# Expert tiles moved inside the image loop, with attention and router rewritten

### What is the reference?

```python
x = x + conv_ref(group_norm(x))        # linear attention, 8 heads of 16
#   q = (elu(wq x) + 1) / 4 ; k = elu(wk x) + 1 ; v = wv x
#   KV = sum_m k v^T per head ; out = (KV^T q) / max(q . sum_m k, 1e-6)
t = tokens(x)                          # 1024 tokens of 128 per image
u = layer_norm(t)
#   q, k, v = split(u @ W_qkv + b) ; q, k lose their mean over channels
#   k2 = k*k / (sum k*k + 1e-7), divided by its norm over tokens
#   q2 = q*q / (sum q*q + 1e-7), divided by its norm over channels
#   kv = sum_n k2 v^T ; attn = v + q2 @ kv / 32
t = t + attn @ W_out + b_out
u = layer_norm(t)                      # normed again inside the experts; 16384 tokens, 8 experts, the best 2 are used
#   logits = u @ Wr + br ; weights = softmax over the two largest
#   y_e = gelu((norm(u) * ln_g[e] + ln_b[e]) @ W1[e] + b1[e]) @ W2[e] + b2[e]   (hidden 512)
t = t + weighted sum of y_e over the two experts
```

### What was edited?

120 of the 135 expert tiles are computed inside the image loop: after each image from the second on, the tiles that the experts' regions already hold in full are found by a small table, and eight of them are computed in that turn, interleaved with the steps of the images. The other 15 (partly filled ones too) follow when all images are through. The up-weights of a tile, scaled and with their bias, are loaded from DRAM for each tile, and the down-weights are read where they stand; before, DVE copied both. The first block's exp and relu become a tanh on ACT and a reciprocal on DVE, from which elu + 1 is formed; keys and values of that block are now separate products. In the second block the query products come out already transposed, the values are not formed as such (their weights are multiplied with the output weights once at the start), and the router's logits come from extra columns of the same products instead of from transposed normed tokens. Argmax is done by comparisons on DVE. The order of steps on each engine is new. The core of the diff (left-out lines are marked):

```diff
 SLOTS = 256
 SUB = SLOTS // P
 REGION = TOKENS + SLOTS
-RING = 8
+PER = 8
+W_RING = 4
+STAGES = IMAGES - 1
 Y_RING = 4
 FFN_TILES = (2 * TOKENS + EXPERTS * (SLOTS - 1)) // SLOTS
-STEPS = TOKENS // SLOTS + 1
+LATE = FFN_TILES - PER * STAGES
 ROW = 132
-ARENA = 17408
+UP = HIDDEN + CHUNKS
+ARENA = 16552
+TRIPLE = [(0, 3), (3, 6), (6, 8)]
+WO = P + 2 * EXPERTS
+KO = P + EXPERTS
 PAD_DEST = 4 * TOKENS
 GN_EPS = LN_EPS = 1e-5
...
+            def load_tile(t, r, i, n):
+                e = sp.value_load(e_tab[0:1, ds(t, 1)], min_val=0, max_val=EXPERTS - 1)
+                if some(t - W_RING + 1):
+                    for half in range(2):
+                        sp.wait_ge(h_ready[half], t - W_RING + 1)
+                sp.dma_start(W1B[i % W_RING], w1_dram[:, ds(e, 1), :].rearrange("p o h -> p (o h)")
+                             ).then_inc(w1_in[i % W_RING], 16)
+                at = sp.value_load(row_tab[0:1, ds(t, 1)], min_val=0, max_val=EXPERTS * REGION)
+                if some(16 * SUB * r):
+                    sp.wait_ge(y_done[i], 16 * SUB * r)
+                sp.dma_start(XS[i][:, :, :], slots_dram[ds(at, SLOTS)].rearrange("(p j) r -> p j r", p=P)
+                             ).then_inc(xs_in[i], 16)
...
+            for n in range(1, IMAGES):
+                if n + AHEAD < IMAGES:
+                    load_image(n + AHEAD)
+                if n + AHEAD - 1 < IMAGES:
+                    load_tokens(n + AHEAD - 1)
+                if n == 1:
+                    sp.wait_ge(w1_stored, 16)
+                sp.wait_ge(tab_ready, n)
+                if n == 1:
+                    sp.wait_ge(xs_done[0], 16 * 2 * TILES)
+                sp.wait_ge(xs_done[n % 2], 16 * 2 * TILES * (n // 2 + 1))
+                for i in range(PER):
+                    load_tile(PER * (n - 1) + i, n - 1, i, n)
             for e in range(EXPERTS):
                 at = sp.value_load(tail_tab[0:1, e:e + 1], min_val=0, max_val=EXPERTS * REGION - SLOTS)
...
+            def key_or_value(name, j, a, signal, n):
+                pe.wait_ge(g_ready, n + 1)
+                for i in range(HALF):
+                    t = j * HALF + i
+                    last = mm(bank(name)[:, i * P:(i + 1) * P], G[:, t * P:(t + 1) * P], W["w0"][:, a:a + P])
+                last.then_inc(signal, 1)
...
-            def b_query_turned(n, h, p):
-                pe.wait_ge(q_scaled, n + 1)
-                pe.wait_ge(bkv_sb, 2 * n + 2)
-                for t in range(TILES):
-                    last = turn(PB[:, t * P:(t + 1) * P], Q2[:, t * P:(t + 1) * P])
-                last.then_inc(qt_psum, 1)
...
+            def keys(j, n):
+                pe.wait_ge(ut_ready[j], n + 1)
+                o = bank(f"bk{j}")
+                mm(o, onesb[0:3, :], k_bias3[0:3, :], stop=False)
+                for i in range(HALF):
+                    t = j * HALF + i
+                    last = mm(o[:, i * P:(i + 1) * P], UT[:, t * P:(t + 1) * P], wkc[:, P:2 * P], start=False,
+                              stop=(i == HALF - 1))
+                last.then_inc(bk_psum[j], 1)
+            def bq0(n, h, p):
+                pe.wait_ge(ut_ready[0], n + 1)
+                freed(pe, n, (ut_ready[1], 0), (rk_read, -1), (kv_bd, 0), (k_read[1], 0),
+                      (kvo_read, -1), (kn_sb, -1), (o1_read[2], -1), (q2_ready[0], -1))
+                mm(bank("bq0"), wkc[:, 0:P], UT[:, 0:512]).then_inc(bq_psum[0], 1)
+            def s2(n, h, p):
+                for t in range(HALF, TILES):
+                    last = mm(bank("s2")[:, 0:P + 1], K2[:, t, :], U[:, t, 0:P + 1], start=False,
+                              stop=(t == TILES - 1))
+                last.then_inc(s2_psum, 1)
+            def s2t(n, h, p):
+                pe.wait_ge(s2_sb, n + 1)
+                freed(pe, n, (o1_read[1], 0), (o1_read[0], 0), (k_read[0], 1),
+                      (at_read[0], 0), (q_read[1], 0), (o2_read[1], -1), (s2t_sb, -1))
+                turn(bank("s2t")[:, 0:P], S2[:, 0:P]).then_inc(s2t_psum, 1)
+            def kvo(n, h, p):
+                pe.wait_ge(s2t_sb, n + 1)
+                freed(pe, n, (kn_sb, 0), (o1_read[2], 0), (q2_ready[0], 0), (ut_ready[1], 0),
+                      (rk_read, -1), (kv_bd, 0), (k_read[1], 0), (kvo_read, -1))
+                mm(bank("kvo")[:, 0:KO], S2T, wo[:, 0:KO]).then_inc(kvo_psum, 1)
+            def q4sa(n, h, p):
+                pe.wait_ge(q4_ready, n + 1)
+                freed(pe, n, (v_sb[1], 1), (k2_ready[0], 0), (at_read[1], 0),
+                      (q_read[0], 0), (v_sb[0], 0), (o2_read[2], -1), (q4_sb, -1))
+                for t in range(HALF):
+                    mm(bank("q4s")[:, t:t + 1], Q4C[:, t * P:(t + 1) * P], one_col[:, 0:1])
+            def values_out(j, n):
+                pe.wait_ge(ut_ready[0], n + 1)
+                pe.wait_ge(ut_ready[1], n + 1)
+                a, b = TRIPLE[j]
+                o = bank(f"o1{j}")
+                mm(o[:, 0:(b - a) * WO], onesb[0:3, :], o_bias3[0:3, 0:(b - a) * WO], stop=False)
+                for t in range(a, b):
+                    last = mm(o[:, (t - a) * WO:(t - a + 1) * WO], UT[:, t * P:(t + 1) * P], wo[:, :], start=False,
+                              stop=(t == b - 1))
+                last.then_inc(o1_psum[j], 1)
+            def attention_out(j, n):
                 pe.wait_ge(kvo_ready, n + 1)
+                pe.wait_ge(q2_ready[0], n + 1)
+                if j:
+                    pe.wait_ge(q2_ready[1], n + 1)
+                a, b = TRIPLE[j]
+                for t in range(a, b):
+                    last = mm(bank(f"o2{j}")[:, (t - a) * (KO + 1):(t - a + 1) * (KO + 1)],
+                              Q2C[:, t * P:(t + 1) * P], KVO)
+                last.then_inc(o2_psum[j], 1)
...
-            def c_router(n, h, p):
-                pe.wait_ge(xnt, 2 * n + 2)
-                if some(n):
-                    pe.wait_ge(rk_sb, n)
-                for t in range(TILES):
-                    last = mm(PSC[:, t * EXPERTS:(t + 1) * EXPERTS], XNT[:, t * P:(t + 1) * P], W["wr"])
-                last.then_inc(lg_psum, 1)
...
+            def rows_in(t, r, i, o):
+                pe.wait_ge(xs_in[i], 16 * (r + 1))
+                for s in range(SUB):
+                    last = turn(o[:, s * P:(s + 1) * P], XS[i][:, s, 0:P])
+                last.then_inc(px, 1)
+            def up(t, r, i, half, o):
+                pe.wait_ge(xt_ready, t + 1)
+                pe.wait_ge(w1_in[i % W_RING], 16 * (2 * r + i // W_RING + 1))
+                if some(t):
+                    pe.wait_ge(h_ready[half], t)
+                for k in range(2):
+                    c = 2 * half + k
+                    last = mm(o[k], W1B[i % W_RING][:, c * P:(c + 1) * P], XT[i % 2])
+                last.then_inc(h_psum[half], 1)
+            def down(t, i, s, o):
+                e = pe.value_load(e_tab[0:1, ds(t, 1)], min_val=0, max_val=EXPERTS - 1)
+                for c in range(CHUNKS):
+                    last = mm(o[:, s * P:(s + 1) * P], H[i % 2][:, c, s * P:(s + 1) * P],
+                              w2_all[:, ds(e, 1), c * P:(c + 1) * P].rearrange("p o d -> p (o d)"),
+                              start=(c == 0), stop=(c == CHUNKS - 1))
+                return last
...
+            def turn_body(im):
...
+                    o21(*im[2])
+                if tiled(im[3]):
+                    tr(0)(im[3])
+                if im[1]:
+                    k1(*im[1])
+                if tiled(im[3]):
+                    upa(0)(im[3])
+                if tiled(im[3]):
+                    tr(1)(im[3])
+                if tiled(im[3]):
+                    upb(0)(im[3])
+                if im[1]:
+                    v0(*im[1])
+                if tiled(im[3]):
+                    tr(2)(im[3])
+                if tiled(im[3]):
+                    upa(1)(im[3])
+                if tiled(im[3]):
+                    upb(1)(im[3])
+                if tiled(im[3]):
+                    dna(0)(im[3])
+                if tiled(im[3]):
+                    dnb(0)(im[3])
+                if im[1]:
+                    q1(*im[1])
+                if tiled(im[3]):
+                    upa(2)(im[3])
+                if tiled(im[3]):
+                    tr(3)(im[3])
+                if tiled(im[3]):
+                    upb(2)(im[3])
+                if tiled(im[3]):
+                    dna(1)(im[3])
+                if tiled(im[3]):
...
+            pe.wait_ge(tab_ready, IMAGES)
+            for t in range(first_late, FFN_TILES):
+                if t + 2 < FFN_TILES:
+                    late_rows(t + 2)
+                if t + 1 < FFN_TILES:
+                    late_up(t + 1)
+                late_down(t)
...
-                act_of(QF, PA, ACT.Exp)
-                act_of(QR, PA, ACT.Relu).then_inc(q_er, 1)
...
+            def tanh_of(buf, name, j, arrived, signal, n):
+                act.wait_ge(arrived[j], n + 1)
```

(200 more changed lines are left out.)

1955 lines of the change are left out of this document (1117 added, 838 removed).

### What did one profiled run look like?

How to read it: one execution, slowest core, us unless ns; L and a number is a source line. 1 busy time by engine, 2 the same in 40 slices (tenths; PEclk the granted TensorE clock), 3 DMA queues, 4 the chain that set the end, 5 groups by cost and what they waited for, 6 DMA issues and landing times.

```text
span 1255.0 us, 26550 instructions
## 1 busy us (share of the span) xinstructions
PE 1043.5 (83%) x6730; PEld 910.1 (73%) x6730; DVE 729.0 (58%) x2793; ACT 726.4 (58%) x2141; POOL 662.5 (53%) x612
## 2 busy tenths in 40 slices
PE   4588898889888988887664999999999999999700
PEld 2467777777676777775563999999999999999600
DVE  5357887867777777876441444444444444444388
ACT  1256777766676766775414555555555555555375
POOL 0012476767666666776673555555555555555400
PEclk9699999988899999999856999999999999999955
DMA  7000121112211211111113222222222222222199
GB/s 277 33 35 34 47 70 57 48 56 68 67 57 60 66 40 52 52 35 35 35 47 97 70 74 65 74 70 71 73 65 74 67 73 68 68 72 68 54 402 375
DMA packets 50452, 102.17 MB, mean 81 GB/s; under 512 B 12460, under 2 KB 30902, under 8 KB 50128
## 3 DMA queue, kind: packets, MB, share of 16 engines
q1 hardware_dynamic: 31104, 58.95, 14.4%
q0 software_dynamic: 16832, 34.12, 8.1%
q10 hardware_dynamic: 2448, 8.39, 1.6%
HBM read 57.72 MB, written 44.60 MB: 82 GB/s over the span
## 4 chain that ended last, share of the span: by engine, by line
PE 62%; issue 11%; DVE 9%; POOL 8%; ACT 4%; DMA 2%; DVEq 0%; POOLq 0%; SPq 0%; ACTq 0%
PE psum L380 58%; POOL slots_dram L1416 6%; PE psum L383 4%; ACT arena L660 4%; DMA arena<-y_dram 2%; DVE arena L1344 2%; POOL arena L1377 1%; DVE arena L1051 1%; DVE arena L1080 1%; DVE arena L1339 1%; DVE arena L1011 1%; DVE arena L1056 0%; DVE arena L1111 0%; DVE arena L1024 0%; ACT xn L660 0%
## 5 line engine op out<-in xcount | busy, mean ns | idle before, releaser
L380 PE MATMUL psum<-arena 128*128 128x128 f32 (+2 forms) x4264 | 659.3, 306 | 13.4 <-DVE arena L1025 8.4
L380 PEld LDWEIGHTS psum<-arena 128*128 128x128 f32 x4264 | 603.5, 195 | 53.5 <-DVE arena L1025 11.5
L660 ACT ACTIVATE arena<-psum 128x128 f32<-128x128 f32 (+4 forms) x647 | 273.0, 455 | 401.9 <-PE psum L383 285.7
L1459 POOL DMA_INDIRECT y_dram<-arena x270 | 271.2, 1005 | 244.4 <-DVE arena L1319 185.0
L1416 POOL DMA_INDIRECT slots_dram<-xn,pos x256 | 258.1, 1008 | 78.5 <-issue 78.2
L660 ACT ACTIVATE arena<-psum,arena 128x256 f32<-128x256 f32 x540 | 237.8, 475 | 3.8 <-PE psum L380 2.1
L1377 POOL TENSOR_TENSOR arena<-arena,m_half 128x1 f32<-128x1 f32 (+2 forms) x48 | 96.2, 2004 | 126.5 <-DVE arena L999 93.8
L1319 DVE TENSOR_TENSOR arena<-psum,arena 128x256 f32<-128x256 f32 x135 | 57.3, 425 | 156.5 <-PE psum L380 156.5
L1299 DVE COPY arena<-w_all 128x512 f32 x135 | 73.9, 547 | 92.1 <-ACT arena L660 76.4
L383 PE MATMUL psum<-cst,arena 128*128 128x128 f32 x526 | 90.1, 279 | 41.1 <-ACT arena L660 23.9
L380 PE MATMUL psum<-wkc,arena 128*128 128x256 f32 (+1 forms) x512 | 111.8, 352 | 0.0
(11 more groups left out here) (144 smaller groups left out, 976.4 us busy)
## 6 DMA issues: line engine op xcount, KB each, us to landing
arena<-slots_dram SPq DMA_DIRECT2D x135, 132.0 KB, 2.1
arena<-y_dram SPq DMA_DIRECT2D x30, 512.0 KB, 8.9
arena<-in_x SPq DMA_DIRECT2D x16, 512.0 KB, 4.4
t_all<-in_xt SPq DMA_DIRECT2D x16, 512.0 KB, 4.9
out_dram<-arena ACTq DMA_DIRECT2D x15, 512.0 KB, 6.6
y_dram<-arena POOLq DMA_INDIRECT x270, 2.4
w_all<-in_w SPq DMA_DIRECT2D x2, 2048.0 KB, 13.6
slots_dram<-xn,pos POOLq DMA_INDIRECT x256
```

The lines of the kernel that those rows point to most:

```text
L380: return nc.tensor.matmul(o, lhsT, rhs, start=start, stop=stop)
L660: return nc.scalar.activation(o, i, f, **kw)
L1459: g.indirect_dma_start(y_dram, bass.IndirectOffsetOnAxis(ap=XS[q][:, j, P:P + 1].bitcast(U32), axis=0), YS[q % 2][:, j, :], None, bounds_c ...
```

### What were the times without the change?

| what | value |
|---|---|
| median time of 3 runs | 1265.42 us (1262.93 to 1265.48) |
| the profiled execution's own time | 1256.86 us |
| its span in the profile | 1255.0 us |
| PE busy, share of the span | 1043.5 us, 83% |
| DVE busy | 729.0 us, 58% |
| ACT busy | 726.4 us, 58% |
| POOL busy | 662.5 us, 53% |
| mean granted clock of PE | 0.92 |
| 0 to 32 us: loads of constants, weights and first images | PE busy 13.71 us |
| 32 to 95 us: the first images enter the pipeline | PE busy 45.03 us, DVE 29.81 us |
| 95 to 540 us: the image loop | PE busy 390.48 us, DVE 341.05 us |
| 540 to 620 us: the last images leave, and the tile table | PE busy 66.04 us |
| 620 to 1190 us: the 135 tiles | PE busy 528.23 us |
| 1190 to 1255 us: combining and storing | DVE busy 54.23 us, DMA at 387 GB/s |

### Did it help?

The kernel now needs 12.3% more time.

| | before | changed |
|---|---|---|
| median | 1264.18 us (4 runs) | 1430.62 us (4 runs: 1410.68, 1424.44, 1436.79, 2050.31) |
| ratio | 1 | 1.1228, interval 1.1105 to 1.1351 |
| span in the profile | 1255.0 us | 1435.0 us |
| PE busy, share of the span | 1043.5 us, 83% | 1073.8 us, 75% |
| DVE busy | 729.0 us, 58% | 943.0 us, 66% |

The changed kernel is 12% slower. Its stretches are read from the profile of 1436.79 us; the full turns there are as long, 75.9 us over seven of them, as in a later run of the same kernel with one step moved, 75.8 us.

What follows compares the result with a forecast made beforehand. PE (about 56 us a turn) and DVE (some 52), nearly full and waiting in order, were taken to bound full turns: start 155, 12 turns at 61 = 732, draining 145, table and late tiles 68, combine 65: 1165 us, range 1095 to 1240.

Steps and rivals of the forecast that it cites:

- Merging fills PE's gaps: Image loop: PE, busy about 32 of 37 us an image, would get eight tiles and one image in each full turn.
- DVE goes to some 52 us a turn, a reciprocal of 512 takes 3.3 us: Merged turn: DVE needs some 52 us, with four reciprocals of 3.3 us an image; features take 20 us instead of 2.6.
- The row that warned: Profile of the kernel before: a reciprocal costs 6.2 ns an element of a row, so 3.3 us for 512.
- PE needs 56 us a turn, 30 of it for eight tiles: Merged turn on PE: eight tiles at 3.73 us, 30 us, plus an image at 26 us instead of 32.
- Two nearly full engines that wait for each other give about 61 us: Full turns: PE at 56 us and DVE at 52, waiting in order, give about 61 us; 12 turns make 732.
- 155 us until the first tiles start: Start of the kernel: loads and three image turns bound by DVE's features and latency take 155 us.
- The combine costs 65 us and stays: End of the kernel: the combine costs 65 us and is unchanged.
- The rival named ahead: Chain PE, ACT, DVE reciprocal, PE serialises with the tiles: turns 70 us, time 1273 us; slower by over 0.2% given 0.10.
- An image takes about 37 us before: Image loop of the kernel before: about 37 us an image, PE busy about 32 and DVE about 28.
- draining: Draining turns, counted after the 12 full turns: 145 us.
- the table and the late tiles: After the draining turns: the table and 15 late tiles take 68 us.

### Why was the prediction wrong?

The main cause of the 12% is that the rewritten image turn is slow by itself, because it goes through DVE's fixed sequence, with four reciprocals of 512 elements of 3.35 us each in it. With a multiplication of the same shape instead the kernel took 1255.0 us against 1417.6 (the mean of the executions of 1410.7 and 1424.4 us), slightly less than the kernel before (1261.4 beside that run). The change, which was forecast at 1165 us, would have been barely faster even without them.

- "Merging fills PE's gaps": right. With all tiles put back after the loop, the rewritten kernel took 1662.3 us; merging is worth about 245 us of that.
- "DVE goes to some 52 us a turn, a reciprocal of 512 takes 3.3 us": right, 54.5 us and 3.35 us. The row that warned was read rightly; what it does to the turn was not.
- "PE needs 56 us a turn, 30 of it for eight tiles": too low. PE was busy 63.9 us in the turns of 76.8. A tile that followed directly on another took it 4.99 us, not the 3.73 us of the tile stage; with the same expert's down-weights for every tile, and so no register read ahead of them, it was 3.88 us. These reads made 2.4 us of PE's busy time a turn and 2.6 us of pauses. Most of the rest is the granted clock, 0.91 on the mean: where it was 0.97, with the multiplication, the same work took 59.2 us, and with the reads out as well 56.8, the forecast's figure. The row of a tile was taken from a stage where its register reads were not in PE's queue at all, for DVE had copied the weights.
- "Two nearly full engines that wait for each other give about 61 us": this is the step that failed most: 74.6 us on the mean of the twelve full turns, 76.8 in the pair measured here. I had put some 5 us on the fuller engine's sum. But the two sums do not lie side by side: an image's steps alternate between PE, ACT and DVE, the tiles only fill part of the gaps, and taking 11.7 us from DVE, the less busy engine, took 12.0 us from the turn. Taking the register reads from PE, about 5 us, took 3.7 to 4.7. Both together took 15.7, and 61 us came out only then.
- "155 us until the first tiles start": too low, the first turn with tiles began at 206 us, and its first output came at 239. Turns without a tile took 61 us, on which PE idled 28 us, nearly all for DVE; with the multiplication they took 52.7 us.
- "The combine costs 65 us and stays": right, 67 us from its first transfer to the end.
- The rival named ahead, the chain of PE, ACT, DVE's reciprocal and PE becoming serial, with 70 us a turn and 1273 us, is what happened, and stronger. Its price had only the turn in it and not the start, and was too low in both.
- "An image takes about 37 us before": slightly high, 36 us by the marks of eight turns. Nothing hangs on it.

The sum with the terms of the profile, whose span is 1435.0 us: 206 us to the first turn with tiles, 895 for the twelve full turns (from the first output of the first to that of the thirteenth turn with tiles), 191 for draining, 76 for the table and the late tiles, 67 for the combine. Of the 270 us missing in the forecast, 163 are the full turns, 51 the start and 46 the draining turns.

That the stalls of PE at a shared bank in PSUM make the turn was ruled out: with the output that they wait for moved ahead of a feature, the turns stayed at 76.8 us (1437.0 us), and PE stood still later.

Left open: why the rewritten turn without tiles is still 50.8 us, and not 36, when the features are formed as before (1328.7 us). One place stands out in the traces: the normalised image of the next turn comes last in DVE's new list, and PE waits for it 9.1 us a turn with the reciprocals and 8.9 us without them, where the kernel before has no such wait; another 4.5 us go to the argmax. No run moved either. DVE's part in it besides the reciprocals (argmax by twice five small operations, tile tables, three-part reads of PSUM) was not taken apart, nor was another order of steps tried.

### What carries over to other kernels?

When steps of one item alternate between engines in a fixed order, don't take the length of a turn from the fullest engine's sum; look at what the turn takes with the added work left out. Work put on DVE, 58% busy before and 71% in the merged turn, cost nearly its whole length here. And a choice that spares one engine a change of tables (tanh for exp) should be priced on the engine that pays: the reciprocals cost 163 us over a multiplication, exp with its table loads 74, so keeping exp would have been 89 us faster than the changed kernel.

### What did the runs show of the hardware?

- A reciprocal in float32 of 128 x 512 took 3353 ns, a multiplication of the same shape 427 ns. The Trainium skill, page "VectorE: DVE Perf Modes", section "Walkthrough: the 8-slice pipeline in each mode", says that it is made by divide operations repeated eight times; the measured slope, (3353 - 353) / 480 = 6.25 ns an element, fits work that is repeated for each element, though no run here shows the repeats themselves.
- Exp among Gelu brought 104 table loads of 1283 ns; tanh among Gelu brought two in the whole kernel. The Trainium skill, page "ScalarE activation tables: per-element evaluation and per-set limits", section "What a function is on this engine", gives the same 1283 ns for a change between two sets and none inside one; the trace agrees.
- Reading the expert from a table into a register of PE ahead of each half of a product cost 1.1 us where one merged tile followed directly on another (4.99 against 3.88 us without the reads) and 0.6 us a tile on the mean. After the loop, with the same reads, nothing shows (3.73 us a tile). It isn't that the place in the table is fixed there: in the turns written out ahead of the loop it is fixed too, and the pause of 0.40 us and the product of 2.43 us are there. What differs is what stands ahead: after the loop eight instructions of up products (1.89 us), inside mostly four (1.03 us). That this is the reason was not tested.
- The granted clock fell to 0.53 in the 4 us after PE had been idle for 4.25 us (620 to 624 us of the changed kernel), about half speed, and over two turns it was 0.91; with the idle times shortened by the multiplication it was 0.97, and the same instructions took 59.2 us instead of 63.9. So a part of what DVE cost was paid on PE.
- At the end of a pass of the loop, every second turn, the engines paused: at 646 us of the changed kernel DVE 2.34 us, ACT 2.03 us and PE 5.66 us (3.4 to 4.4 us at the three others in the trace), and PE's clock was 0.63 in the 4 us from 650 us on. Its cost was not measured by itself.
